# Macaron block (experts, linear attention, experts): routing front rearranged, attention reordered, stages joined without a drain

### What is the reference?

```python
x = x + 0.5 * ffn(layernorm(x))      # the same weights both times
x = x + attn(layernorm(x))
x = x + 0.5 * ffn(layernorm(x))

def ffn(xt):                          # 15 experts, 3 for each token, F = 256, and a shared one, FS = 512
    scores = softmax(xt @ gate_w.T)
    topk_w, topk_idx = top_k(scores, 3)
    topk_w = topk_w / (sum(topk_w) + 1e-20)
    y = sum over the 3 experts: topk_w * ((gelu(g) * xh * geglu_mult) @ fc2_w.T + fc2_b)
        where xh, g = xt @ fc1_w.T + fc1_b
    return y + shared expert of the same form over all tokens

def attn(x):                          # 16 heads, 8 keys and 16 values each
    delta = shifted(x) - x
    low = tanh((x + delta * mu_x) @ W_x1)
    xr, xw, xk, xv, xg = x + delta * (low @ W_x2 + x_bias)
    r, k, v, g = xr @ W_r, xk @ W_k, xv @ W_v, xg @ W_g
    w = -exp(tanh(xw @ W_w1) @ W_w2 + b_w2)
    for each token:
        o = r . S + (r . u k) v
        S = exp(w) * S + k v
    o = (o - mean) * rsqrt(var + eps)          # by head
    return ((o * gn_w + gn_b) * silu(g)) @ W_o
```

### Which lines change?

The blocks of routing and of the routed experts end without a drain of GpSimd, and between the first layer of experts and attention the clearing of the semaphores with its barrier is gone; between attention and the second layer it stays. In routing, ScalarE rather than VectorE copies the logits out of PSUM and folds the shared expert's weights; the steps of a chunk are spread over one more turn of the loop, and the last three chunks' counts come behind the first of the shared expert's products rather than ahead of them. In attention, ScalarE takes the carry of the state from chunk to chunk (`carry`) and the negative mean, GpSimd the product with the reciprocal deviation of the heads (`normalised`) and the offset of the norm; both were VectorE's. The order of the steps is a new one on all engines, and the places in PSUM are given out anew, with new waits to match: receptance, key and value now all go through the first place.

The core of the diff; left out are the other waits of the new places in PSUM, and the rest of the new orders of attention on each engine.

```diff
@@ -251,7 +251,7 @@
                 w1_e = w1[:, :].rearrange("p (e c) -> p e c", e=E)
                 parts = [(0, 8), (8, 20), (20, NT)]
                 halves = [(0, 16), (16, NT)]
-                block = sc.enter_context(nc.Block())
+                block = sc.enter_context(nc.Block(no_gpsimd_drain=True))
...
                     def find(c):
                         cs = slice(c * TC, (c + 1) * TC)
-                        dve.wait_ge(s_lg, c + 1)
-                        dve.tensor_copy(logits[:, cs, :],
...
-                    def fold_shared():
-                        dve.wait_ge(s_ws2, 32)
-                        for k in range(KFS):
-                            last = dve.tensor_scalar(ws2[:, k, :], ws2[:, k, :], gms[:, k:k + 1], None, ALU.mult)
-                        ch.link(last)
-                        dve.tensor_copy(ws2s[:, 0, :, :], ws2[:, :, :]).then_inc(s_fold, 1)
-                        dve.wait_ge(s_fold, 1)
+                    def fold_low():
+                        dve.wait_ge(s_fold, KFS + 1)
                         dve.tensor_tensor(ws2s[:, 1, :, :], ws2[:, :, :], ws2s[:, 0, :, :].bitcast(FP32),
                                           ALU.subtract).then_inc(s_fold, 1)
...
-                    for c in range(NC + 3):
+                    for c in range(NC + 4):
                         if c < NC:
                             stats(c)
                         if 1 <= c <= NC:
                             scales(c - 1)
-                        if c >= 3:
-                            find(c - 3)
-                        if c == 1 and first:
+                        if c >= 4:
+                            find(c - 4)
+                        if c == 2 and first:
                             split_bias()
-                        if c == 7:
+                        if c == 6:
+                            ws1_low()
+                        if c == 8:
+                            x_low(0)
                             soften(0)
-                        if c == 8:
+                        if c == 10:
                             shares(0)
-                            ws1_low()
-                        if c == 9:
-                            x_low(0)
-                    soften(1)
-                    count()
-                    if first:
-                        pads()
-                    place(0)
-                    turn(0, (fold_shared, lambda: place(1), lambda: shares(1), lambda: place(2)))
-                    turn(1, (blocks, words, fill))
+                    def positions():
+                        count()
+                        if first:
+                            pads()
+                        place(0)
+                        soften(1)
+                    turn(0, (positions, lambda: place(1), fold_low, lambda: place(2)))
+                    turn(1, (lambda: shares(1), blocks, words, fill))
...
+                    def keep_logits(c):
+                        act.wait_ge(s_lg, c + 1)
+                        act.activation(logits[:, c * TC:(c + 1) * TC, :],
+                                       psL[c % 2].rearrange("p (i e) -> p i e", e=GE)[:, :, 0:E],
+                                       ACT.Copy).then_inc(s_lgsb, 1)
+
+                    def fold_high():
+                        act.wait_ge(s_ws2, 32)
+                        for k in range(KFS):
+                            act.activation(ws2[:, k, :], ws2[:, k, :], ACT.Copy, scale=gms[:, k:k + 1]).then_inc(s_fold, 1)
+                        act.wait_ge(s_fold, KFS)
+                        act.activation(ws2s[:, 0, :, :], ws2[:, :, :], ACT.Copy).then_inc(s_fold, 1)
...
+                        if c == 0:
+                            act.preload_act_table(ACT.Exp)
+                            soft_part(1)
+                            act.preload_act_table(ACT.Gelu)
...
-                    for c in range(NC + 2):
+                    for c in range(NC + 4):
+                        if c >= 4:
+                            keep_logits(c - 4)
                         if c < NC:
                             deviation(c)
-                        if c >= 2:
-                            scored(c - 2)
+                        if c == NC - 1:
+                            act.preload_act_table(ACT.Exp)
                         if 1 <= c <= NC:
                             norm(c - 1)
-                            turned(c - 1)
+                        if 2 <= c < NC + 2:
+                            turned(c - 2)
+                        if 3 <= c < NC + 3:
+                            scored(c - 3)
                         if c == 4:
                             act.wait_ge(s_ws, 32)
                             act.activation(ws1s[:, 0, :, :], ws1[:, :, :], ACT.Copy).then_inc(s_whi, 1)
                         if c == 5:
                             x_high(0)
-                        if c == NC - 1:
-                            act.preload_act_table(ACT.Exp)
-                        if c == NC:
+                        if c == 6:
+                            fold_high()
+                        if c == NC + 1:
                             soft_part(0)
-                    soft_part(1)
...
                     def turn(c):
                         pe.wait_ge(s_xlo, c + 1)
+                        if c == 0:
+                            pe.wait_ge(s_wlo, 1)
                         for f in range(KFS):
                             fc1(c, f)
+                            if f == 0 and c == 0:
+                                ranks(NC - 3)
+                                ranks(NC - 2)
+                            if f == 1 and c == 0:
+                                ranks(NC - 1)
                             if f == 1 and c:
...
-                    for c in range(NC):
-                        turn_x(c)
-                        if c:
-                            turn_s(c - 1)
-                        scores(c)
-                        if c >= 3:
-                            ranks(c - 3)
-                    turn_s(NC - 1)
-                    for c in range(NC - 3, NC):
-                        ranks(c)
-                    pe.wait_ge(s_wlo, 1)
+                    for c in range(NC + 2):
+                        if c < NC:
+                            turn_x(c)
+                        if 1 <= c <= NC:
+                            scores(c - 1)
+                        if c >= 2:
+                            turn_s(c - 2)
+                        if 4 <= c <= NC:
+                            ranks(c - 4)
                     for c in range(NC):
...
                 b1 = KD * 2 * F
-                block = sc.enter_context(nc.Block())
+                block = sc.enter_context(nc.Block(no_gpsimd_drain=True))
...
+                    def offset(n):
+                        pool.wait_ge(S["rs"], n + 1)
+                        after(pool, S["y"], n)
+                        pool.tensor_tensor(nb[:, :], nm[:, :], rs[:, :], ALU.mult).then_inc(S["nb"], 1)
...
+                    def normalised(n):
+                        pool.wait_ge(S["gs"], n + 1)
+                        o_h = o[:, :, :].rearrange("p i (h v) -> p (i h) v", v=DV)
+                        pool.tensor_tensor(o_h, o_h, bcast(gs[:, :], 2, DV), ALU.mult).then_inc(S["on"], 1)
...
-                    def scales(sd, mv, rs, nb, done):
-                        ch.link(dve.reciprocal(rs[:, :], sd[:, :]))
-                        dve.scalar_tensor_tensor(nb[:, :], mv[:, :, 0], -1.0, rs[:, :], ALU.mult,
-                                                 ALU.mult).then_inc(done, 1)
...
-                        scales(sd, mv, rs, nb, S["rs"])
+                        dve.reciprocal(rs[:, :], sd[:, :]).then_inc(S["rs"], 1)
...
-                        at = ((0, 1), (2, 0), (1, 3), (0, 1), (1, 3))[i][k]
+                        at = ((1, 3), (2, 1), (3, 3), (2, 1), (2, 3))[i][k]
...
-                    def carry(n, b):
-                        after(dve, S["P"], 16 * (n - 1) + 4 * b + 4)
-                        dve.tensor_copy(St[:, 4 * b:4 * b + 4, 0:1],
-                                        St[:, 4 * b:4 * b + 4, C:C + 1]).then_inc(S["ca"], 1)
...
                     def normalise(n):
                         dve.wait_ge(S["gsd"], n + 1)
-                        ch.link(dve.reciprocal(gs[:, :], gv[:, :]))
-                        dve.tensor_tensor(o_h, o_h, bcast(gs[:, :], 2, DV), ALU.mult).then_inc(S["on"], 1)
+                        after(dve, S["on"], n)
+                        dve.reciprocal(gs[:, :], gv[:, :]).then_inc(S["gs"], 1)
...
                     def body(it):
+                        do(recur, it - 1, 7)
+                        do(mix, it, 2, 0)
+                        do(mix, it, 1, 1)
+                        do(moments, it + 1)
+                        do(normalise, it - 2)
+                        do(recur, it - 1, 8)
+                        do(mix, it, 2, 1)
+                        do(recur, it - 1, 9)
+                        do(mix, it, 3, 1)
```

(209 more changed lines are left out.)

244 lines of the change are left out of this document (89 added, 155 removed).

### What did one profiled run look like?

How to read it: one execution, slowest core, us unless ns; L and a number is a source line. 1 busy time by engine, 2 the same in 40 slices (tenths; PEclk the granted TensorE clock), 3 DMA queues, 4 the chain that set the end, 5 groups by cost and what they waited for, 6 DMA issues and landing times. The chain is left out here.

```text
span 1633.4 us, 29225 instructions
## 1 busy us (share of the span) xinstructions
PE 1415.6 (87%) x8822; PEld 1119.8 (69%) x8823; DVE 893.1 (55%) x2156; ACT 822.8 (50%) x1707; POOL 895.1 (55%) x737
## 2 busy tenths in 40 slices
PE   4699969999999639999999996367998899999992
PEld 3478869999999514454545544246787899999991
DVE  6864513333333226999999999358543233333330
ACT  4333436666666315555465453152343566666660
POOL 3377725555555425787777776125773355555552
PEclk9899979999999858988899998668999999999996
DMA  8365635555555341001111000324564455555555
GB/s 295 108 214 180 228 93 91 90 92 90 91 91 93 48 138 52 13 14 52 65 65 53 26 14 26 102 79 162 181 221 146 96 92 91 89 89 92 85 83 113
DMA packets 140475, 165.15 MB, mean 101 GB/s; under 512 B 20227, under 2 KB 124995, under 8 KB 139811
## 3 DMA queue, kind: packets, MB, share of 16 engines
q0 software_dynamic: 42192, 61.14, 21.4%
q1 hardware_dynamic: 89750, 94.57, 19.1%
q10 hardware_dynamic: 8448, 8.39, 1.5%
HBM read 88.38 MB, written 84.80 MB: 106 GB/s over the span
## 5 line engine op out<-in xcount | busy, mean ns | idle before, releaser
L936 PE MATMUL m_eph<-m_exT,m_ew1s 128*128 128x128 f32 x3520 | 432.0, 276 | 0.0
L936 PEld LDWEIGHTS m_eph<-m_exT,m_ew1s 128*128 128x128 f32 x3520 | 413.5, 193 | 0.4 <-issue 0.3
L898 DVE SCALAR_TENSOR_TENSOR m_eaT<-m_eph,m_ew1s,m_ege 128x128 f32<-128x128 f32 x440 | 134.2, 347 | 410.5 <-ACT m_ege L864 410.5
L830 POOL DMA_INDIRECT sum_scratch<-m_ey,m_esidx x110 | 170.9, 1553 | 177.2 <-DVE m_esidx L889 173.6
L864 ACT ACTIVATE m_ege<-m_eph,m_ew1s 128x128 f32<-128x128 f32 x440 | 137.4, 363 | 218.7 <-PE m_eph L936 218.6
L849 ACT ACTIVATE m_ew1s<-m_w 128x1028 f32 x220 | 233.0, 1059 | 25.2 <-issue 15.2
L362 POOL DMA_INDIRECT xg_scratch<-m_xg,m_pos x192 | 198.1, 1032 | 78.3 <-issue 58.2
L947 PE MATMUL m_epy<-m_w,m_eaT 128*128 x880 | 226.6, 380 | 0.0
L722 PE MATMUL m_ph<-m_xTs,m_ws1s 128*128 128x512 f32 x768 | 185.6, 400 | 10.9 <-DVE m_aT L547 10.9
L1182 POOL TENSOR_TENSOR t_P<-t_S,t_rT 128x512 f32<-128x512 f32 x128 | 162.1, 1274 | 56.3 <-DVE t_S L1286 42.4
L722 PEld LDWEIGHTS m_ph<-m_xTs,m_ws1s 128*128 128x128 f32 x768 | 146.6, 193 | 44.9 <-DVE m_aT L547 8.1
(11 more groups left out here) (194 smaller groups left out, 1991.7 us busy)
## 6 DMA issues: line engine op xcount, KB each, us to landing
m_exg<-xg_scratch SPq DMA_DIRECT2D x220, 136.0 KB, 2.2
m_w<-in_fc_wT SPq DMA_DIRECT2D x30, 512.0 KB, 5.2
t_part<-sum_scratch SPq DMA_DIRECT2D x16, 512.0 KB, 5.8
m_w<-in_fc_wT SPq DMA_DIRECT2D x30, 256.0 KB, 6.5
m_xg<-in_x SPq DMA_DIRECT2D x8, 512.0 KB, 7.4
sum_scratch<-m_xr ACTq DMA_DIRECT2D x8, 512.0 KB, 5.2
x_scratch<-t_x SPq DMA_DIRECT2D x8, 512.0 KB, 2.9
t_xr<-x_scratch SPq DMA_DIRECT2D x8, 512.0 KB, 3.9
```

The lines of the kernel that those rows point to most:

```text
L830: pool.indirect_dma_start(out=sums[b % 2][:, :], out_offset=bass.IndirectOffsetOnAxis(ap=sidx[b % R][:, 0:1], axis=0), in_=y[b % R][:, :], ...
L898: last = dve.scalar_tensor_tensor(aT[q % 2][:, f, :], ph[q % 2][:, f, :], w1s[q % R][:, b1 + f:b1 + f + 1], ge[q % 2][:, f, :], ALU.add, A ...
L936: last = pe.matmul(ph[q % 2][:, f, :], w1s[q % R][:, k * 2 * F + f * P:k * 2 * F + (f + 1) * P], xT[q % 2][:, k, :], start=k == 0, stop=k ...
```

### What were the times without the change?

| | us |
|---|---|
| time, median of 3 runs | 1630.32 |
| lowest and highest run | 1628.63, 1634.74 |
| the profiled execution's own time | 1635.08 |
| its span in the trace | 1633.4 |
| busy TensorE products / weight loads | 1415.6 / 1119.8 |
| busy VectorE / ScalarE / GpSimd | 893.1 / 822.8 / 895.1 |

### What did the forecast say?

VectorE was taken to bound attention, with TensorE close behind, and a circle through ScalarE and TensorE to bound routing. Savings of 22 + 6 + 2 + 12 = 42 us gave 1588 us, between 1556 and 1618.

### What happened to the run time?

Run time went down by 3.1%.

The kernel after takes 1583.99 us, median of four runs (1581.93 to 1585.11), against 1631.02 us (1628.63 to 1634.74): 2.9% less. The ratio on record, 0.9689 with a 95% interval of 0.9657 to 0.9722, is not that of these two medians, which is 0.9712, but its interval holds that too. Forecast were 1588 us. The profiled span fell from 1633.4 to 1583.2 us.

A forecast was written before the change was run, and what follows sets the result against it.

The forecast's parts named there:

- all three terms: Savings forecast for attention, 22 us, the joints, 6 and 2 us, and the two routings, 12 us; 42 us in all.
- attention was put at 22 us: In attention, about half of the 40.4 us of work leaving VectorE was to be saved, 22 us.
- the joints at 8: At block ends, 6 us at the first joint and 2 us more for the other ends without a drain.
- the two routings at 12: In routing, some 6 us saved for each of two routings, 12 us in all.
- a circle of waits through ScalarE and TensorE: In routing, copy, scores, norm and transpose set a turn of 5.53 us; spreading over more turns opens the circle.
- 0.7 us off each of 8 turns: In each routing, spreading the circle over more turns was to save 0.7 us for each of 8 turns.
- that 1 us: In each routing, starting the shared products ahead of the last counts was to save 1 us.
- the one joint in view, 6 of 10.2 us: Between GpSimd's last scatter-add and attention's first load, 6 us of the 10.2 us gap was to be saved.
- the 2 us "for the other ends": At the other block ends, going without a drain was to save 2 us more.
- the half: In attention, about half of VectorE's 40.4 us counted, as TensorE has little room and projections wait for PSUM; 22 us.
- The rival: In attention, receptance, key and value in one place lengthen each chunk by 6 us, 48 us in all: 1658 us; slower 0.07.

### Why the time was forecast well and its three parts were not

The sum was forecast as 42 us, and the medians fell by 47.0. The three places where the time fell are those that were named. But all three terms were mis-sized by more than the runs' noise: attention was put at 22 us and gave 12.5 (8 to 18 by its interval), the joints at 8 and gave 14.6 (12 to 20), the two routings at 12 and gave 22.6 (17 to 27), each measured by that part of the change alone on the old kernel. That the sum came within 5 us is luck: one term was too large and two were too small.

- **The main cause is the routing front, 22.6 us of the 47.** The prediction saw a circle of waits through ScalarE and TensorE, 5.53 us a turn, and took 0.7 us off each of 8 turns, 11.2 us over the two routings, and 1 us in each for starting the shared expert's products ahead of the last counts; it rounded these 13.2 us down to 12. The step that failed is that 1 us. With the order at the seam between the loop and the shared expert put back, on TensorE and on VectorE, and the rest of the change kept, the kernel lost 9.1 us; up to the shared expert's last copy its two routings were 3.9 and 5.8 us longer. Before, the first product could not start until VectorE had found the top three of the last chunk; VectorE filled part of that product's time with counting and placing the rows, and then still waited, 1.0 us in the first routing and 3.4 us in the second. Now the product runs during the last finds and is ready when they end. (With the counts alone put back and the placing left behind the product, the kernel lost 13.8 us and VectorE waited 6.5 us in the first routing: with that one order changed alone the seam is no better than the old one, and by the traces some 4 us worse.)
- **The turns of the routing** came out near their 11.2 us: 13.5 us of the front are left for them and for ScalarE's work. Between the first and the last copy of a transposed chunk both routings took 36.3 us before, and 31.5 and 28.4 after, 0.7 and 1.1 us less for each of 7 intervals. ScalarE's part, copying the logits and folding the weights, was not in the sum; given back to VectorE it costs 5.3 us in the medians, which is within their noise, and 5.2 in the two routings of the trace. If that holds, some 8 us are the turns' own, an estimate. Not all of the earlier start is kept: from the first shared product to the last copy of its result the second routing takes 157.0 us, against 153.5 before.
- **The drain** was undervalued. It was rated at the one joint in view, 6 of 10.2 us, and that is what it was: without the drain but with the semaphores still cleared, the gap is 3.6 us, so the drain costs 6.6 us and the clearing 0.8. The step that failed is the 2 us "for the other ends". With the drains alone taken out of the old kernel, the gap behind the first routing's last copy fell from 8.5 to 3.4 us, and that behind the program's last store from 22.1 to 19.5, 7.7 us together. At the first routing's end the drain instruction itself lasts 9.1 us, and it counts even though GpSimd is done 2.6 us ahead of that copy. With the faster routing and the drain kept, GpSimd is the last to be done, and the gap behind the same copy is 13.2 us, against 4.8 with both changed: there the drain costs some 8 us. In the second routing GpSimd is done 17 to 22 us ahead of the shared expert's last copy, and from that copy to the next block are 3.4 us with and without the drain.
- **Attention** was forecast to use half of the 40.4 us taken from VectorE, since TensorE stands close behind. The step that failed is the half. VectorE's busy time in a turn fell by 4.6 us, the turn by 1.7. That TensorE's products stand close behind agrees with the runs: with half of the projections' products left out the turn fell by 2 more, to 47.8 us, and VectorE was the busiest again at 95.4 of 100 us. Whether it was their load or the length of the chain through them is not shown. A rival stands open as well: the granted clock over four turns rose from 0.92 to 0.98, and by the turns at different clocks within one kernel, about 0.1 us for 0.01, some 0.7 of the 1.7 us can be the clock's, an estimate; no run changed the clock alone. By single traces 7 to 10 of the 12.5 us lie between the first scan and the last.
- **The rival**, that receptance, key and value behind one another in one place would lengthen each turn by 6 us, did not occur: a turn is 1.7 us shorter. VectorE's waits ahead of the mixing of tokens (`t_tm`) did shift, from products, 7.8 us over all of attention, to GpSimd's work, 20.6 us against 0.6.

### What carries over to other kernels?

At the seam between two stages, look for the first work of the new one that a place in one engine's order alone holds behind the last work of the old one; here that was worth 9.1 us, two thirds of what the loop ahead of it gave, with the orders of both engines changed; with VectorE's alone changed nothing was gained. A drain at the end of a block costs what it outlasts the other engines by, here 5.1, 6.6, 0 and 2.6 us at four ends, so its price has to be read at each joint, and again after any change that alters who is last. Work taken off the busiest engine is worth the distance to the next limit, not its own length: here 1.7 of 4.6 us a turn, and part of that may be the clock's.

### What did the runs show of the hardware?

The carry of the state, a copy of 128x4 elements, took about 0.15, 0.52, 1.24 and 1.69 us on VectorE, at the same four places of most turns. The timeline of the kernel before shows what the long ones have in common:

```profile
787.50 2.17 POOL L1182 TENSOR_TENSOR t_P<-t_S,t_rT 128x512 f32<-128x512 f32 x1 [0.86 <-DVE t_S L1286]
788.45 1.24 DVE L1273 COPY t_S<-t_S 128x4 f32<-128x4 f32 x1
...
792.73 2.36 POOL L1146 TENSOR_TENSOR t_x<-t_part 128x1024 f32<-128x1024 f32 x1
793.43 1.69 DVE L1273 COPY t_S<-t_S 128x4 f32<-128x4 f32 x1
```

Each ends with GpSimd's instruction, at 789.7 and 795.1 us. On ScalarE the same copy takes 0.20 us. The Trainium skill, page "SBUF — State Buffer", section "SBUF: two separate sides", has VectorE, in a mode with two ports or with two inputs in SBUF, and GpSimd hold one shared pair of ports in turn, each for a whole instruction; the trace agrees, with 1.69 us for a copy that takes 0.15 us elsewhere. So most of the 25.2 us that the 32 copies took was waiting. Two other instructions of VectorE, unchanged in the diff, grew: the difference of shifted tokens from 1201 to 1755 ns in the mean, and the sum that follows it from 1200 to 1426 ns. That these two wait for the same ports was not tested.

The drain of GpSimd at the end of a block lasted 9.1, 6.6, 7.9 and 2.5 us at the four ends of the kernel before. What sets its length was not tested.
